# Two attention and expert layers on one core: where the first weights are split, when the first tiles run, and how the routing's table is laid out

## The chip, the cores and the metric

The kernel runs on one core of a Trainium2 chip, as one program. The metric is the device time of one execution in microseconds; the times below are a median of three runs. The engines of the core work side by side and meet by semaphores: TensorE (PE in the profile, with PEld for its weight loads), VectorE (DVE), ScalarE (ACT), GpSimd (POOL), and SyncE (SP), which here issues most of the transfers. POOL issues the transfers that gather rows by an index.

## What is computed

16 sequences of 256 tokens with 128 features (4096 tokens, 32 token tiles of 128) go through two layers. Each layer is an attention with 16 heads and a mixture of 8 experts, both with a residual around a layer norm. The attentions differ (a has latent projections and rotary tables, b is the plain one); the experts' weights are the same in both layers.

```python
def ffn(x, gate_w, gate_b, w1, b1, w2, b2):      # x: 4096 x 128, E = 8, F = 512
    logits = x @ gate_w + gate_b
    topv, topi = top_k(logits, 2)
    topw = softmax(topv)
    routing = zeros_like(logits).at[arange(T)[:, None], topi].set(topw)
    for e in range(8):
        h = gelu(x @ w1[e] + b1[e])              # 128 -> 512
        acc += (h @ w2[e] + b2[e]) * routing[:, e, None]
    return acc

x = x + attention_a(layernorm(x), ...)
x = x + ffn(layernorm(x), ...)
x = x + attention_b(layernorm(x), ...)
x = x + ffn(layernorm(x), ...)
```

## The kernel before

The work is written out by hand for each engine, in the order in which that engine runs it: a Python function for every engine and stage (`attention_a`, `attention_b`, `experts`, and small ones for a step), and semaphores between them. Nothing is moved by a scheduler.

**Attention.** 64 units for each of a and b: eight chunks of two sequences, eight units in each (two heads). ACT takes the exponents (L1412), POOL masks them (L585), PE multiplies them with the values (L1750). In the last three chunks of a, DVE also routes the first 16 token tiles (`route_first`): it chooses two experts a token, ranks tokens, and builds one-hot tables, `lane_hot` (L1064, which of 128 lanes a token gets) and `block_hot` (L1051, L1054, in which block). PE multiplies these (`tokens_of`, L1682: 32 products, `lane_hot` stationary, `block_hot` moving), and the sum is a table that says which token stands in which slot (`sources`, L1075 to L1081). Attention b does it in the same way for layer 2.

**The end of an attention** (the epilogue) is a list of steps that every engine goes through: turn the last values back, `gate_t` and `gate` of chunk 6, `out_t` and `out` (the output projection, L1715), layer norm of chunk 7 (statistics on DVE, L763 to L772; the root on POOL, L577; xn on ACT, L1397), `gate_t` (PE L1693, copied by ACT L1407) and `gate` (L1725) of chunk 7, and DVE's choice of experts for the last tokens. Between these steps W1 is cut into halves for products of fp32 accuracy: ACT writes the high halves of all 8 experts (`highs`, L1450, 128x1024 each), DVE subtracts them for the low halves (`lows`, L1151). SP then copies the two halves of the first four tiles' experts, 256 KB each, from one place in SBUF to another (L541). PE turns the rows of the first two tiles (`first_tiles`: `turn_rows`, L1762) and makes the first up product (`up`, L1657 to L1659) ahead of `gate_t` of chunk 7.

**Experts.** Two expert slots a token and the padding of each expert's last tile make 39 tiles of 256 rows. POOL gathers a tile's rows in two transfers (`gather_rows`, L598) into a ring `xg` of `AHEAD` = 8 tiles. PE turns them (L1762), ACT takes the high half (L1431), DVE the low half (`split_rows`, L1144), PE makes the up product (L1657 to L1659) and, behind ACT's Gelu (L1443), the down product (L1977), DVE adds the bias (`finish`, L1305), and SP stores the rows (L561). The rows of b2 are loaded by SP (L553) when all tokens are attended, and DVE's split of tile 2 waits for it. The first nine tiles (`EARLY`) hold tokens of the first half alone, so they need no table of the second half. That second table is made while tiles 0 to 5 run: `route_second` gives DVE a piece behind `finish` of each tile, and at tile 6 (`TABLE_AT`) PE makes the table, DVE fills in the experts of the later tiles (`late_experts`, L1095 to L1104), writes `source`, and POOL's gathers of tile 9 may start.

Results come back by gathers too: `gather_results` (L707, 64 a layer, into a ring `got` of 16) and `add_expert_rows` (L1371, weighted, into X). From tile 32 on POOL puts two result gathers behind each tile's rows, 24 a layer (`RESULTS`). Of layer 1's other 40 the first eight come in chunk 0 of attention b (`gathers_at`, `adds_at`) and the rest in its later chunks. In layer 2 all 40 stand behind the last store.

Lines in this document without a word on it are those of the kernel before.

Of the kernel before, what the change touches and what calls it, by code (L numbers as in the profile page):

```python
# [18 lines left out]
P = 128  # L19
# [16 lines left out]
AHEAD = 8  # L36
BY_DMA = TILES
# [4 lines left out]
RESULTS_AT = FIRST_DONE + AHEAD + 1  # L42
ADDED_AT = FIRST_DONE + 5
RESULTS = 6 * CT
TABLE_AT = EARLY - 3
# [208 lines left out]
def gathers_at(unit):  # L254

    c, u = divmod(unit, UNITS)
    if c == 0:
        return (3, range(2 * u, 2 * u + 2)) if u < 4 else None
    return (c + 3, range(u, u + 1)) if c + 3 < NCH else None


def adds_at(unit):

    c, u = divmod(unit, UNITS)
    if c == 0:
        return (3, range(2 * u - 2, 2 * u)) if 1 <= u < 5 else None
# [30 lines left out]
def results_at(i):  # L297


    k = 2 * i  # L300
    return (k // (2 * CT), range(k % (2 * CT), k % (2 * CT) + 2)) if 0 <= k < RESULTS else None


def program(nc, x, c_attn_w, c_attn_b, q2l_w, q2l_b, kv2l_w, kv2l_b, l2o_w, l2o_b, wqk_w, wqk_b, cproj_w, cproj_b,
# [4 lines left out]
    normed_tiles = normed.rearrange("(t p) d -> p t d", p=P)  # L309
    rows_out = nc.dram_tensor("expert_rows", [TILES * ROWS, D], F32, kind="Internal").ap()  # L310

    with ExitStack() as ctx:  # L312
# [19 lines left out]
        W1 = sb("W1", [P, E * F])  # L332
# [8 lines left out]
        scratch2 = sb("scratch2", [1, 1])  # L341
        mark = sb("mark", [1, 8])
# [73 lines left out]
        block_hot = sb("block_hot", [P, 2, BLOCKS, NH], F16)  # L416
        with ExitStack() as hot:
            lane_hot = sb("lane_hot", [P, 2, P, NH], F16, hot)
# [32 lines left out]
        with ExitStack() as moe:  # L451
            xg = sb("xg", [P, AHEAD, RB, D], F32, moe)
            xg_hi = sb("xg_hi", [P, 2, ROWS], F32R, moe)
# [4 lines left out]
            sb("kept_free", [P, 800], F32, moe)  # L458
            every_hi = sb("every_hi", [P, E * F], F32R, moe)
            every_lo = sb("every_lo", [P, E * F], F32R, moe)  # L460
            w1_hi = sb("w1_hi", [P, 4, F], F32R, moe)
            w1_lo = sb("w1_lo", [P, 4, F], F32R, moe)
# [29 lines left out]
            "turned", "turned_hi", "split", "high", "low", "staged", *(f"sent{r}" for r in range(4)), "up_ready", "gelu_ready",  # L492
            "down_ready", "bias_ready", "y_ready", "stored0", "stored1", "stored2", "stored3",
            "got_used")} for n in "12"}
        rows_landed = [sem(f"rows{r}") for r in range(AHEAD)]
        got_landed = [sem(f"got{k}") for k in range(RING)]
# [10 lines left out]
        def _(sp):  # L507
# [19 lines left out]
            for n, e_ in (("a", "1"), ("b", "2")):  # L527
# [7 lines left out]
                def weights(i):  # L535
# [4 lines left out]
                    for ring, every in ((w1_hi, every_hi), (w1_lo, every_lo)):  # L540
                        sp.dma_start(ring[:, i % 4, :].bitcast(F32), every[:, bass.ds(e * F, F)].bitcast(F32)).then_inc(me[f"sent{i % 4}"], 16)  # L541
# [1492 lines left out]
```

## Time and profile before

| | before |
|---|---|
| time, median of three runs (lowest, highest) | 1215.72 us (1206.48, 1219.13) |
| the profiled execution, its span | 1214.67 us, 1212.9 us |
| mean granted clock of PE | 0.901 |
| PE busy | 1030.9 us (85%) |
| PE's weight loads | 799.0 us (66%) |
| POOL busy | 757.6 us (62%) |
| DVE busy | 753.0 us (62%) |
| ACT busy | 651.5 us (54%) |
| moved by DMA | 86.91 MB, 72 GB/s on average |

1.77 us of the profiled execution lie outside its span. Attention a ends with its last value product at 450.0 us of the span, the experts of layer 1 with their last down product at 627.9, attention b at 979.05, and the experts of layer 2 near 1153. A busy share is a mean over these stages: PE's 85% is 100% in one stage and nothing in the tail, so what a step costs has to be read in the stage where it stands. The granted clock tells which of two levels PE had: 1.00 is 2.4 GHz and 0.50 is 1.2 GHz. An idle time in a row stands behind the operation, with what ended it; "issue" means that the profile shows nothing that the engine waited for.

### The profile page before, as it was taken

The numbers are of one execution on the slowest core, as the hardware profiler recorded it, in microseconds if no ns is written. First come the engines' busy times: TensorE is split into PE (matmuls) and PEld (weight loads), VectorE is DVE, ScalarE is ACT, GpSimd is POOL, SyncE is SP. The second block draws the span as 40 slices with busy tenths as digits, with TensorE's granted clock in tenths as the row PEclk, the third lists the DMA queues.
The fourth block names the chain that finished last, engine by engine and source line by source line (L and its number), as shares of the span: only waits on it lengthen the run. The fifth ranks groups of instructions, "written<-read, shape, count | busy, mean of one in ns | idle before, by whom it ended". The sixth has DMA issues, their size and how long they took to land. (4 is left out here: it accounts for less than half of the span.)

```text
span 1212.9 us, 29831 instructions
## 1 busy us (share of the span) xinstructions
PE 1030.9 (85%) x11227; PEld 799.0 (66%) x11227; DVE 753.0 (62%) x1852; ACT 651.5 (54%) x1191; POOL 757.6 (62%) x824
## 2 busy tenths in 40 slices
PE   4899999999988985899977899999988958999900
PEld 3666767676665665899974566666655647999900
DVE  5878878788989943622345677777767545322332
ACT  1376676777755543355554667667754334455500
POOL 2688888888866745076745477676533261576665
PEclk9899999999998885899997999999987658999955
DMA  9000000000000004377830000000000024577632
GB/s 259 2 2 2 2 11 11 2 11 11 3 11 2 10 13 136 115 241 246 239 119 14 6 17 23 23 17 23 10 10 1 10 78 170 168 243 243 196 96 69
DMA packets 78733, 86.91 MB, mean 72 GB/s; under 512 B 16066, under 2 KB 50754, under 8 KB 78594
## 3 DMA queue, kind: packets, MB, share of 16 engines
q1 hardware_dynamic: 67154, 64.79, 15.9%
q0 software_dynamic: 9088, 18.63, 6.6%
q8 instruction: 93, 1.52, 0.6%
q10 hardware_dynamic: 2352, 1.58, 0.5%
q14 instruction: 46, 0.38, 0.1%
HBM read 27.56 MB, written 16.52 MB: 36 GB/s over the span
## 5 line engine op out<-in xcount | busy, mean ns | idle before, releaser
L1412 ACT ACTIVATE PT<-PS 128x768 f32<-128x768 f32 x256 | 207.1, 809 | 135.2 <-PE PS L1918 81.1
L585 POOL TENSOR_SCALAR_AFFINE_SELECT PT<-PT 128x512 f32<-128x512 f32 x256 | 179.2, 700 | 140.6 <-ACT PT L1412 140.1
L598 POOL DMA_INDIRECT xg<-normed,source x156 | 149.3, 957 | 116.3 <-DVE source L1081 69.5
L1443 ACT ACTIVATE hid<-PS,b_cols 128x256 f32<-128x256 f32 x312 | 122.4, 475 | 94.2 <-PE PS L1659 93.1
L1977 PE MATMUL PS<-W,hid 128*128 x1248 | 154.8, 278 | 1.5 <-ACT hid L1443 1.4
L707 POOL DMA_INDIRECT got<-expert_rows,slot_of x128 | 121.9, 953 | 49.1 <-issue 33.8
L1977 PEld LDWEIGHTS PS<-W,hid 128*128 128x128 f32 x1248 | 148.8, 195 | 2.2 <-issue 2.1
L1305 DVE TENSOR_TENSOR y_rows<-PS,b_rows 128x256 f32<-128x256 f32 x78 | 33.1, 424 | 154.8 <-PE PS L1977 137.0
L1750 PE MATMUL PS<-PT,v_aug 128*32 128x256 f32 (+1 forms) x2048 | 117.9, 351 | 2.1 <-POOL PT L585 1.8
L1657 PE MATMUL PS<-xg_hi,w_hi 128*128 128x256 f32 x312 | 98.1, 314 | 24.2 <-DMA w_lo<-every_lo 17.1
L1732 PE MATMUL PS<-causal_b,ident_b 128*128 128x256 bf16 x512 | 104.1, 288 | 15.6 <-DVE q_aug L1252 15.0
L625 POOL TENSOR_TENSOR straight<-whole,C 128x512 f32<-128x512 f32 x64 | 83.0, 1297 | 17.3 <-ACT whole L1472 17.3
L1658 PE MATMUL PS<-xg_hi,w_lo 128*128 128x256 f32 x312 | 91.1, 292 | 0.0
L1659 PE MATMUL PS<-xg_lo,w_hi 128*128 128x256 f32 x312 | 91.1, 292 | 0.0
L943 DVE TENSOR_REDUCE M<-PS 128x2 f32<-128x512 f32 x128 | 87.2, 681 | 0.0
L1750 PEld LDWEIGHTS PS<-PT,v_aug 128*32 128x32 f32 x2048 | 56.0, 114 | 41.9 <-issue 11.3
L942 DVE TENSOR_REDUCE M<-PS 128x2 f32<-128x256 f32 x128 | 54.0, 422 | 43.6 <-PE PS L1821 42.8
L1739 PE MATMUL PS<-C,M 128*128 128x128 f32 x256 | 58.1, 310 | 26.5 <-DVE M L943 14.7
L1657 PEld LDWEIGHTS PS<-xg_hi,w_hi 128*128 128x128 f32 x312 | 62.1, 199 | 26.3 <-issue 17.8
L1732 PEld LDWEIGHTS PS<-causal_b,ident_b 128*128 128x128 bf16 x512 | 41.3, 101 | 57.1 <-DVE q_aug L1252 31.6
L935 DVE TENSOR_REDUCE M<-PS 128x4 f32<-128x1024 f32 x64 | 77.8, 1216 | 0.0
L674 POOL TENSOR_TENSOR ks<-whole,minus 128x512 fp32r<-128x512 f32 x32 | 40.7, 1272 | 52.7 <-ACT minus L1548 52.7
(300 smaller groups left out, 3022.6 us busy)
## 6 DMA issues: line engine op xcount, KB each, us to landing
w_hi<-every_hi SPq DMA_DIRECT2D x78, 256.0 KB
w_lo<-every_lo SPq DMA_DIRECT2D x78, 256.0 KB
expert_rows<-y_rows SPq DMA_DIRECT2D x78, 128.0 KB
normed<-xn SPq DMA_DIRECT2D x16, 256.0 KB, 2.3
xg<-normed,source POOLq DMA_INDIRECT x156
W<-in_L_ffn_w_dram SPq DMA_DIRECT2D x1, 2048.0 KB, 13.8
got<-expert_rows,slot_of POOLq DMA_INDIRECT x128, 2.7
out_dram<-X SPq DMA_DIRECT2D x8, 256.0 KB, 2.5
```

The costliest lines, as they stand in the source:

```text
L585: nc.gpsimd.affine_select(out=diagonals, in_=diagonals, pattern=[[0, 4], [1, P]], compare_op=ALU.is_ge, fill=0.0, base=0, channel_multipli ...
L598: nc.gpsimd.indirect_dma_start(out=xg[:, i % AHEAD, b_, :], out_offset=None, in_=normed if i >= EARLY else normed[0:NH * P, :], in_offset= ...
L707: nc.gpsimd.indirect_dma_start(out=got[:, at, :], out_offset=None, in_=rows_out if c >= RESULTS // (2 * CT) else rows_out[0:FIRST_DONE * R ...
L943: ins = v.tensor_reduce(M[:, 1, cols], PS[:, banks, P:3 * P], AX, ALU.max, negate=True)
L1412: s.activation(PT[:, unit % 2, pair, :, :, :], PS[:, 4:6, 0:3 * P].rearrange("p h (a q) -> p a h q", q=P), ACT.Exp).then_inc(m["exp_done"], 1)
L1443: ins = s.activation(hid[:, r % 2, k, :], h_bank[r % 2][k // 2][:, k % 2 * ROWS:(k % 2 + 1) * ROWS], ACT.Gelu, bias=b1_cols[:, bass.ds(e * ...
L1657: t_.matmul(o, w_hi, x_hi, start=start, stop=False, skip_group_check=True)
L1658: t_.matmul(o, w_lo, x_hi, start=False, stop=False, skip_group_check=True)
L1659: return t_.matmul(o, w_hi, x_lo, start=False, stop=True, skip_group_check=True)
L1732: t_.matmul(diagonal, ident_b[:, :], causal_b[:, :].unsqueeze(1).broadcast_to([P, 2, P]), start=True, stop=False, skip_group_check=True)
L1750: ins = t_.matmul(bank[6][j * L:(j + 1) * L, at + kb * P:at + S], v_aug[:, unit // UNITS % 2, 2 * b_ + kb, g * G + j, :], PT[:, unit % 2, ...
L1977: ins = t_.matmul(y_bank[r % 2][:, b_ * P:(b_ + 1) * P], hid[:, r % 2, k, b_ * P:(b_ + 1) * P], W2[:, bass.ds(e * F + k * D, D)], start=(k ...
```

## The change

Five things are changed.

1. **W1's halves.** They are made once, in chunks 1 to 4 of attention a: ACT writes the high half of one expert (`high_half`, 128x512) at units 8, 12, to 36, DVE the low half a unit later (`low_half`), and SP stores both in DRAM (`keep_halves`, 16 transfers of 256 KB, tensor `halves_w1`). `highs` and `lows` are gone from both epilogues. A tile's weights are one load of 512 KB from DRAM into `w1_ring`. SP issues the first four ahead of keeping the normed rows of chunks 6 and 7.
2. **First tiles among the epilogue's steps.** `turn_rows(0)` stands behind `gate_t` of chunk 6, `turn_rows(1)` behind `out_t`, both up products behind `out`. ACT loads Gelu's table by a dummy and does Gelu of tile 0 ahead of xn of chunk 7. DVE splits tile 0 behind `gate` of chunk 6 and tile 1 behind the statistics.
3. **Second routing packed.** `route_second(i)` comes ahead of `finish(i)` and its pieces are cut anew; PE makes the table at tile 5, behind the up product of tile 6, in one of the banks of the down products. `late_experts` now stands directly ahead of `sources`.
4. **Rings and results.** `xg` has 12 tiles. POOL issues all remaining rows and behind them 32 result gathers; DVE adds three a tile from tile 28 (`adds_in`). So chunk 0 of attention b has no result gathers left, and layer 2 has 32 behind the last store. The roots for attention b's first layer norms stand among the result gathers.
5. **Lanes side by side.** `lane_hot` is laid out by token tile, then lane (it was lane, then tile): the lanes of a tile lie side by side for PE, and DVE's writes go 256 bytes apart.

PE at the end of attention a, from the gate of chunk 6 to the first up product. `C,xg` are `turn_rows`, `C,Y` is `out_t`, `a_out_w,y_t` is `out`, `xg_hi,w...` the up product. Before:

```order
L1725 MATMUL PS<-gate,gate_in 128x8 [waits a_freed_act]
L1725 MATMUL PS<-gate,gate_in 128x8 x3
L1711 MATMUL PS<-C,Y 128x128 [waits a_freed_dve]
L1711 MATMUL PS<-C,Y 128x128 x3
L1715 MATMUL PS<-a_out_w,y_t 128x128 [waits a_freed_act]
L1715 MATMUL PS<-a_out_w,y_t 128x128 x3
L1762 MATMUL PS<-C,xg 128x128 [waits rows0,m1_slots_ready]
L1762 MATMUL PS<-C,xg 128x128
L1762 MATMUL PS<-C,xg 128x128 [waits rows1]
L1762 MATMUL PS<-C,xg 128x128
L1657 MATMUL PS<-xg_hi,w_hi 128x256 [waits m1_sent0,m1_split]
```

Now, at the same rows of PE's program:

```order
L1767 MATMUL PS<-C,xg 128x128 [waits rows0,m1_slots_ready]
L1767 MATMUL PS<-C,xg 128x128
L1730 MATMUL PS<-gate,gate_in 128x8 [waits a_freed_act]
L1730 MATMUL PS<-gate,gate_in 128x8 x3
L1716 MATMUL PS<-C,Y 128x128 [waits a_freed_dve]
L1716 MATMUL PS<-C,Y 128x128 x3
L1767 MATMUL PS<-C,xg 128x128 [waits rows1]
L1767 MATMUL PS<-C,xg 128x128
L1720 MATMUL PS<-a_out_w,y_t 128x128 [waits a_freed_act]
L1720 MATMUL PS<-a_out_w,y_t 128x128 x3
L1662 MATMUL PS<-xg_hi,w_ring 128x256 [waits sent0,m1_split,experts_loaded]
```

The two turns have moved from behind `out` to places ahead of it, and the up product waits for its own load (`sent0`) where it waited for the two copies.

DVE in the experts, from the tile whose `finish` is followed by `lane_hot` to the next tiles. `xg_lo` is `split_rows`, `y_rows` is `finish`. Before:

```order
L1305 TENSOR_TENSOR y_rows<-PS,b_rows 128x256
L1064 TENSOR_TENSOR lane_hot<-lane_no,lane_f 128x1024 x4
L1051 TENSOR_TENSOR block_hot<-block_no,block_f 128x1248
L1054 TENSOR_TENSOR block_hot<-block_hot,token_no 128x1248 [waits dve_own]
L1144 TENSOR_TENSOR xg_lo<-PS,xg_hi 128x256 [waits m1_turned_hi]
L1138 TENSOR_LOAD expert_of
L1138 ISA x2
L1305 ISA [waits m1_down_ready,m1_stored0]
L1305 TENSOR_TENSOR y_rows<-PS,b_rows 128x256
L1051 TENSOR_TENSOR block_hot<-block_no,block_f 128x1248
L1054 TENSOR_TENSOR block_hot<-block_hot,token_no 128x1248 [waits dve_own]
L1144 TENSOR_TENSOR xg_lo<-PS,xg_hi 128x256 [waits m1_turned_hi]
```

Now:

```order
L1065 SCALAR_TENSOR_TENSOR lane_f<-block_f,slot_f 128x2x16 [waits dve_own]
L1084 TENSOR_TENSOR lane_hot<-lane_no,lane_f 128x64x16 [waits dve_own]
L1084 TENSOR_TENSOR lane_hot<-lane_no,lane_f 128x64x16
L1161 TENSOR_LOAD expert_of
L1161 ISA x2
L1311 ISA [waits m1_down_ready]
L1311 TENSOR_TENSOR y_rows<-PS,b_rows 128x256
L1167 TENSOR_TENSOR xg_lo<-PS,xg_hi 128x256 [waits m1_turned_hi]
L1071 TENSOR_TENSOR block_hot<-block_no,block_f 128x1248
L1074 TENSOR_TENSOR block_hot<-block_hot,token_no 128x1248 [waits dve_own]
L1084 TENSOR_TENSOR lane_hot<-lane_no,lane_f 128x64x16 x2
L1161 TENSOR_LOAD expert_of
```

The table's parts have moved ahead of `finish` and in part one tile sooner, and the four `lane_hot` instructions write the new layout.

POOL near the end of the experts of layer 1. `xg` are a tile's rows, `got` the results, `rstd` and `shift` the root for attention b. Before, from the first result gather on:

```order
L707 DMA got<-expert_rows,slot_of 128x128 [waits m1_stored2,m1_stored3,m1_stored1,m1_stored0]
L707 DMA got<-expert_rows,slot_of 128x128
L598 DMA xg<-normed,source 128x128 [waits m1_turned]
L598 DMA xg<-normed,source 128x128
L707 DMA got<-expert_rows,slot_of 128x128 x2
```

Now, from the last gather of rows on:

```order
L621 DMA xg<-normed,source 128x128
L730 DMA got<-expert_rows,slot_of 128x128 [waits m1_stored2,m1_stored3,m1_stored1,m1_stored0]
L730 DMA got<-expert_rows,slot_of 128x128 x15
L600 TENSOR_TENSOR rstd<-var_eps,neg_half 128x4 [waits b_var_ready]
L602 TENSOR_TENSOR shift<-neg_mean,rstd 128x4 [waits b_root_ready]
L730 DMA got<-expert_rows,slot_of 128x128 [waits m1_got_used] x8
```

The result gathers stood between the rows of the last tiles; now they follow all of them in one run, with a root after 16 and another after 24.

The diff, cut to its core:

```diff
-AHEAD = 8
+AHEAD = 12
-RESULTS_AT = FIRST_DONE + AHEAD + 1
 ADDED_AT = FIRST_DONE + 5
-RESULTS = 6 * CT
-TABLE_AT = EARLY - 3
+ADDS = 3
+RESULTS = 8 * CT
+TABLE_AT = 5
+SPLIT_AT = UNITS
...
+def adds_in(i):
+    k = ADDS * (i - ADDED_AT)
+    end = RESULTS if i == TILES - 1 else min(k + ADDS, RESULTS)
+    return range(k, end) if i >= ADDED_AT else range(0)
+def split_at(unit):
+    e, r = divmod(unit - SPLIT_AT, 4)
+    return e if r == 0 and 0 <= e < E else None
...
-            lane_hot = sb("lane_hot", [P, 2, P, NH], F16, hot)
+            lane_hot = sb("lane_hot", [P, 2, NH, P], F16, hot)
...
-                    for ring, every in ((w1_hi, every_hi), (w1_lo, every_lo)):
-                        sp.dma_start(ring[:, i % 4, :].bitcast(F32), every[:, bass.ds(e * F, F)].bitcast(F32)).then_inc(me[f"sent{i % 4}"], 16)
+                    sp.dma_start(w1_ring[:, i % 4, :, :].bitcast(F32), halves_w1[bass.ds(e * P, P), :, :]).then_inc(sent[i % 4], 16)
...
+                    if n == "a" and c < E // 2:
+                        keep_halves(2 * c)
+                        keep_halves(2 * c + 1)
                     keep(c, gate_norm_b(c))
                 sp.wait_ge(me["slots_ready"], 1)
-                sp.wait_ge(me["low"], E // 2)
...
                 for i in range(4):
                     weights(i)
-                keep(NCH - 1, gate_norm_b(NCH - 1))
+                for c in range(NCH - 2, NCH):
+                    keep(c, gate_norm_b(c))
...
                     gather_rows(m, i)
...
-                    if i >= RESULTS_AT:
-                        gather_results(n, *results_at(i - RESULTS_AT))
...
+                for c in range(RESULTS // (2 * CT)):
+                    gather_results(n, c)
+                    if n == "1" and c in (1, 2):
+                        root(att_sems["b"], c, c - 1)
...
-                    v.tensor_tensor(lane_hot[:, k, lanes_, :], lane_no[:, lanes_, :], lane_f[:, k, at].unsqueeze(1).broadcast_to([P, P // 2, NH]),
+                    v.tensor_tensor(lane_hot[:, k, :, lanes_].rearrange("p t l -> p l t"), lane_no[:, lanes_, :], lane_f[:, k, at].unsqueeze(1).broadcast_to([P, P // 2, NH]),
...
+            def low_half(e):
+                dve.wait_ge(high, e + 1)
+                cols = W1[:, e * F:(e + 1) * F]
+                v.tensor_tensor(cols.bitcast(F32R), cols, w1_hi[:, e % 2, :].bitcast(F32), ALU.subtract).then_inc(low, 1)
...
+                    if i <= TABLE_AT:
+                        route_second(i)
                     finish(i)
-                    if i < TABLE_AT:
-                        route_second(i)
-                    if i >= ADDED_AT:
-                        add_expert_rows(n, *results_at(i - ADDED_AT), False)
+                    add_results(n, adds_in(i))
...
+            def high_half(e):
...
+                s.activation(w1_hi[:, e % 2, :], W1[:, e * F:(e + 1) * F], ACT.Copy).then_inc(high, 1)
+            def last_chunk(n, m, st):
+                me = moe_sems["1" if n == "a" else "2"]
+                turned_high(me, 1)
+                s.activation(scratch3[:, :], C[0:1, 0:1], ACT.Gelu)
                 act.wait_ge(b1_loaded, 16)
+                gelu(me, 0)
+                normal(n, st.c, gate_norm_b(st.c), st.c, range(CT), 1 if n == "b" else 0)
...
-            def first_tiles(m):
-                pe.wait_ge(m["slots_ready"], 1)
-                for i in range(2):
-                    turn_rows(m, i)
-                up(m, 0)
+            def first_tiles(m, s):
+                if (s.kind, s.c) == ("gate_t", NCH - 2):
+                    pe.wait_ge(m["slots_ready"], 1)
+                    turn_rows(m, 0)
+                elif s.kind == "out_t":
+                    turn_rows(m, 1)
+                elif s.kind == "out":
+                    pe.wait_ge(experts_loaded, 32)
+                    up(m, 0)
+                    up(m, 1)
```

## Rows read from the trace of the kernel before

**Rows 1.** Busy us by stretch: length, PE, PEld, DVE, ACT, POOL, granted clock, DMA

```profile
193.10:240.80 47.70, 47.38 (x705) 33.51 (x705) 38.41 (x93) 33.62 (x58) 40.66 (x42) 1.00 0.03 8
338.00:400.00 62.00, 55.62 (x795) 38.82 (x794) 55.38 (x118) 35.85 (x59) 41.94 (x42) 0.94 0.02 6
446.00:482.00 36.00, 21.02 (x113) 17.26 (x112) 15.01 (x52) 14.27 (x26) 21.88 (x22) 0.50 0.33 106
486.08:504.68 18.60, 16.25 (x135) 15.72 (x136) 14.89 (x46) 7.82 (x20) 0.00 (x0) 1.00 0.44 154
520.00:588.00 68.00, 68.00 (x597) 68.00 (x596) 17.54 (x44) 39.11 (x100) 48.45 (x53) 1.00 0.76 238
```

**Rows 2.** Timeline, end of attention a: start, us, engine, line, idle before and its end

```profile
453.41 1.11 PE L1693 MATMUL PS<-C,xn 128*128 128x128 f32 x4 [1.48 <-ACT xn L1397]
...
458.72 2.07 PE L1715 MATMUL PS<-a_out_w,y_t 128*128 128x128 f32 x8 [0.69 <-ACT y_t L1407]
...
465.48 1.65 ACT L1397 ACTIVATE xn<-X,shift,rstd 128x128 f32<-128x128 f32 x4 [3.41 <-POOL shift L579]
...
470.21 0.55 PE L1657 MATMUL PS<-xg_hi,w_hi 128*128 128x256 f32 x1 [8.56 <-DMA w_lo<-every_lo]
...
472.90 1.05 PE L1693 MATMUL PS<-C,xn 128*128 128x128 f32 x4
...
476.72 1.85 PE L1725 MATMUL PS<-gate,gate_in 128*128 128x8 f32 x8 [2.76 <-ACT gate_in L1407]
...
486.08 0.42 DVE L1144 TENSOR_TENSOR xg_lo<-PS,xg_hi 128x256 fp32r<-128x256 f32 x1 [4.20 <-issue]
```

**Rows 3.** Timeline, both tables of layer 1 and the first gathers behind the second

```profile
428.74 3.15 PE L1682 MATMUL PS<-block_hot,lane_hot 128*128 128x46 f16 x32
...
506.17 4.95 PE L1682 MATMUL PS<-block_hot,lane_hot 128*128 128x78 f16 x32
...
512.40 0.19 DVE L1081 CAST source<-table 128x60 int32<-128x60 f32 x1
...
514.10 0.94 POOL L598 DMA_INDIRECT xg<-normed,source  x1 [0.31 <-issue]
...
518.02 0.44 PE L1762 MATMUL PS<-C,xg 128*128 128x128 f32 x2 [1.11 <-DMA xg<-normed,source]
```

**Rows 4.** Timeline, end of attention b and layer 2's source table

```profile
981.82 1.92 POOL L598 DMA_INDIRECT xg<-normed,source  x1 [0.30 <-issue]
...
984.05 0.94 POOL L598 DMA_INDIRECT xg<-normed,source  x1 [0.30 <-issue]
...
986.72 2.06 PE L1715 MATMUL PS<-b_out_w,y_t 128*128 128x128 f32 x8
...
1004.67 1.84 PE L1725 MATMUL PS<-gate,gate_in 128*128 128x8 f32 x8 [2.75 <-ACT gate_in L1407]
...
1014.25 0.42 DVE L1144 TENSOR_TENSOR xg_lo<-PS,xg_hi 128x256 fp32r<-128x256 f32 x1 [4.42 <-issue]
...
1039.90 0.19 DVE L1081 CAST source<-table 128x60 int32<-128x60 f32 x1
```

**Rows 5.** Three lines by themselves: count, shortest/median/longest ns, first and last start

```profile
L1450 ACT ACTIVATE every_hi<-W x8: 1045/1047/1049, 450.6 to 986.6; 128x1024 fp32r<-128x1024 f32 x8
...
L1151 DVE TENSOR_TENSOR every_lo<-W,every_hi x8: 1214/1216/1219, 452.7 to 992.1; 128x1024 fp32r<-128x1024 f32 x8
...
L1064 DVE TENSOR_TENSOR lane_hot<-lane_no,lane_f x16: 681/685/1779, 396.1 to 1027.7; 128x1024 f16<-128x1024 f16 x16
```

**Rows 6.** Groups of instructions in 1156:1213, the tail: count, busy us, mean ns, idle before

```profile
L1371 DVE SCALAR_TENSOR_TENSOR X<-got,weight,X 128x128 f32<-128x128 f32 x40 | 14.1, 352 | 37.6 <-DMA got<-expert_rows,slot_of 37.6
```

**Rows 7.** Timeline, POOL's first and last result gather of the tail

```profile
1156.60 0.94 POOL L707 DMA_INDIRECT got<-expert_rows,slot_of  x1 [6.95 <-issue]
...
1205.26 0.94 POOL L707 DMA_INDIRECT got<-expert_rows,slot_of  x1 [0.30 <-issue]
```

**Rows 8.** Waits of PE in 646:672, the start of attention b: us, times, longest

```profile
PE PS L1732 <- DVE q_aug L1252: 3.9, 2, 3.0
```

More of the change, by code:

```diff
@@ L35 @@
 NH = NT // 2
-AHEAD = 8
-BY_DMA = TILES
+AHEAD = 12
 RING = 4 * CT
@@ L256, in gathers_at @@
     c, u = divmod(unit, UNITS)
[L257 to L259 removed]
+    return (c + 3, range(u, u + 1)) if c and c + 3 < NCH else None
 def adds_at(unit):
@@ L491, in program @@
             "gap_ready", "exp_ready", "mask_ready", "rank_ready", "rank_copied", "hots_ready", "table_ready", "table_copied", "slots_ready",
-            "turned", "turned_hi", "split", "high", "low", "staged", *(f"sent{r}" for r in range(4)), "up_ready", "gelu_ready",
+            "turned", "turned_hi", "split", "up_ready", "gelu_ready",
             "down_ready", "bias_ready", "y_ready", "stored0", "stored1", "stored2", "stored3",
@@ L495, in program @@
         rows_landed = [sem(f"rows{r}") for r in range(AHEAD)]
+        high, low, low_kept = sem("high"), sem("low"), sem("low_kept")
+        high_kept = [sem(f"high_kept{r}") for r in range(2)]
+        sent = [sem(f"sent{r}") for r in range(4)]
         got_landed = [sem(f"got{k}") for k in range(RING)]
@@ L610, in early_rows @@
             def early_rows(n):
-                for i in range(4, AHEAD):
+                for i in range(4, EARLY):
                     gather_rows(moe_sems[n], i)
@@ L714, in experts @@
                 att = "a" if n == "1" else "b"
-                for i in range(AHEAD, TILES):
+                for i in range(EARLY, TILES):
                     if i == EARLY:
@@ L1128, in route_first @@
                 elif d in (11, 12):
+                    if d == 11:
+                        for r in range(2):
+                            dve.wait_ge(high_kept[r], 16 * E // 2)
                     lane_hots(0, d - 11)
@@ L1168, in close @@
                     closing(m, w, s, n == "a")
-                    if s.kind == "turn":
-                        dve.wait_ge(experts_loaded, 32)
-                        lows(me, 0)
-                        lows(me, 1)
+                    if s.kind == "gate" and s.c == NCH - 2:
+                        split_rows(me, 0)
                     if s.kind == "out":
@@ L1357, in experts, with add_results @@
-                for j in range(TILES - ADDED_AT, RESULTS // 2):
-                    add_expert_rows(n, *results_at(j), j == RESULTS // 2 - 1)
+                dve.wait_ge(m["got_used"], RESULTS)
                 weigh(1, m)
+            def add_results(n, rows):
+                for k in rows:
+                    add_expert_rows(n, k // (2 * CT), range(k % (2 * CT), k % (2 * CT) + 1), False)
             def add_expert_rows(n, c, rows, settle=True):
@@ L1681, in tokens_of @@
                     for t in range(NH):
-                        ins = t_.matmul(at, lane_hot[:, k, :, t], block_hot[:, k, 0:BLOCKS if h else FIRST_BLOCKS, t], start=(k + t == 0),
+                        ins = t_.matmul(at, lane_hot[:, k, t, :], block_hot[:, k, 0:BLOCKS if h else FIRST_BLOCKS, t], start=(k + t == 0),
                                         stop=(k == 1 and t == NH - 1), skip_group_check=True)
```

165 lines of the change are left out of this document (68 added, 97 removed).

## The prediction

> **What bounds the kernel now.** I first cut the span by stage and held PE's busy time against each stretch [rows 1]. In a chunk of attention a PE is busy 47.38 of 47.70 us, DVE 38.41, ACT 33.62: PE is the bound, and small work on ACT or DVE fits beside it. Later, where DVE also routes, DVE has 55.38 of 62.00 and PE 55.62: either can be late. In the steady tiles of the experts PE has no gap (68.00 of 68.00, granted 1.00). The weak place is the end of an attention, 21.02 of 36.00 us at a granted 0.50, which is 1.2 GHz.
>
> I then read that end in order of time [rows 2]. PE comes to the first up product at 470.21 after 8.56 us of idling on a half of W1 that was split, and copied, only here. The gate's transposes of the last chunk stand behind that product (472.90), the gate behind them (476.72), and DVE's split of tile 2 at 486.08 waits 4.20 us more, for the b2 load that SP issues when all tokens are attended. From 486.08 to the source table at 512.40 all hangs on DVE's routing and the table on PE [rows 3]; tile 9's gathers start behind it. The second layer has the same shape [rows 4]. At the end of the run PE is idle and POOL issues 40 gathers, one each 1.25 us [rows 7].
>
> **The change, step by step** (against the profiled run's own 1214.67 us, 1.05 below the median).
>
> Halves in attention a. Eight ACT copies and eight DVE subtractions of 512 columns, 0.52 and 0.61 us by half the rows for 1024 [rows 5], come one in four units; SP's 16 stores meet queues that carry 8 GB/s [rows 1]. PE's work hides them: +0.5. Without that cover they cost 8 x 1.13 = 9, so 0 to +10. One weight load of 512 KB for two of 256 moves the same bytes at a DMA share of 0.76: no price.
>
> lane_hot turned round. DVE now writes 2-byte elements 256 bytes apart; no row shows that. Bounds for 1024 elements are 0.685 us, the contiguous form's median, and 1.779, its slowest; between them lies the fp32 subtraction with 1.216 [rows 5]. I take 1.216, since the new writes, like fp32, no longer lie two to a word: +0.53 for each of the line's 16. Four stand in attention a where DVE is as full as PE, 2.1 us; four in attention b, hidden if DVE has room there, 2.1 if not. With POOL's masks beside them I take +3 for both (0 to +5). Four stand in each layer's second routing, counted below. The Trainium skill, VectorE: DVE Perf Modes, section Mode 2×_1P, gives two results a cycle only to 16-bit operands whose step is one, and so speaks against this edit: by it the write falls to twice 0.685, 1.37 us, and those 2.1 would be 2.7. On PE lane_hot is the stationary side and becomes contiguous, but the 32 products take 3.15 us for 46 moving columns and 4.95 for 78 [rows 3], 68 and 63 ns a column, and the moving side stays as it was: 0, at best −3 a table.
>
> End of attention a. Without ACT's split, xn of chunk 6 no longer comes late: the 1.48 us of idle before its transposes [rows 2] go, say −1.4. Two turns of rows (0.44 at 518.02 [rows 3], say 0.53 each at this clock) now stand ahead of the output product, which so starts 0.4 before 458.72; X, statistics and xn move with it, and the last xn is done at 466.7, not 467.1. The two up products, 2.7 us each (470.21 to 472.90), run inside that wait, from 460.4 to 465.8. The transposes end at 467.1, their copy takes 0.6, and the gate starts at 467.7 for 476.72: −9.0. Choosing and the b2 load stay behind it, so 486.08 becomes 477.1. If the first weights or the second split are late, 3 of it are lost: −6 to −10.
>
> End of attention b. Here the gathers of the first tiles have only started, and they are late next. The fourth starts at 984.05 behind one of 1.92 us that ran beside DVE's big subtraction [rows 4]; without that it starts at 983.1. From a gather's start to PE's turn of it 3.92 us pass (514.10 to 518.02 [rows 3]), so the second turn starts at 987.0 and, with turn (0.5) and gate (1.9) ahead of it, the output product at 989.4 for 986.72. In the first layer xn starts 4.69 us after that product ends (460.79 to 465.48) and takes 1.65: here it ends at 997.8, with the up products done at 997. The gate starts at 998.7 for 1004.67: −6.0 (−3 to −8).
>
> From DVE's split to the table. Before, 26.3 us. Of the 18.6 to the last block_hot DVE is busy 14.89 [rows 1]; packing takes 2.4 of its gaps, the slower lane_hots add 2.1: 18.3. PE's table, 4.95, now stands right behind it, the six table operations take 1.4: 24.7, so −1.6. In layer 2 the distance was 25.65 [rows 4]: −1.0. Bounds −3 and 0 each.
>
> Tiles 9 to 38. POOL issues 60 row gathers as fast as the ring of 12 allows, then 32 result gathers. At the tail's 1.2486 us (1156.60 to 1205.26 in 39 steps [rows 7]) that is 115 us from the table, where PE's tiles took as long (512.40 to about 628): even, with two roots among them. The last adds so come about 2.8 later than before, counted from the table: +2.8 (0 to +5). Queued on DVE behind a late add is the split of a tile two ahead, and PE waits for that; the cover is about 1 us.
>
> Chunk 0 of attention b loses eight gathers and eight adds. PE waits 3.9 us for q_aug in its first units [rows 8], behind such adds and statistics on DVE: −4 (−1 to −6).
>
> Tail. 32 gathers for 40 save 8 x 1.2486 = 10. finish(38) now stands behind three adds on DVE, so the tail starts near 118.1 after the table for 116.7 (1039.90 to 1156.60): −8.6 (−10 to −6).
>
> Sum: 0.5 + 3 − 9.0 − 6.0 − 1.6 − 1.0 + 2.8 − 4 − 8.6 = −23.9, or 1190.8. Predicted: 1191.
>
> **The rivals.** A, DVE stalls PE. Three adds a tile wait for gathers that take 3.75 us where a tile takes 3.43; over the ten tiles from 28 on that is 3.2, about 3.5 a layer with the finish queued behind: 1191 + 7 = 1198. For it: the thin cover. Against: PE needs as long as POOL anyway, so the adds are seldom far behind.
>
> B, attention a grows by the uncovered halves, 9: 1200. For it: they queue ahead of the reductions that PE waits for, and DVE is full later. Against: 38.41 of 47.70.
>
> C, on the other side: gathers slow down. The 92 of each layer decide when it ends; at +0.13 us each (1.38 apart) the gain of 23.9 is gone, at +0.20 the time is 1228. The mechanism would be an add on DVE holding up the gather beside it: 64 such adds of 0.352 [rows 6] give 22, or 1213. For it: the one gather of 1.92 [rows 4]. Against: in the tail adds run between all 40 gathers, and their starts stay 1.25 apart. The Trainium skill, SBUF — State Buffer, section Who interferes with whom, has a rule of this kind: a DVE instruction with two SBUF inputs contends with a GpSimd instruction that reads SBUF. The tail's even starts don't show it for these adds.
>
> D, better: the table quickens too (−1.3 a layer), epilogues, start of attention b and tail reach their bounds: 0.5 + 1 − 10 − 8 − 3 − 3 + 1 − 6 − 10 = −37.5, 1177.
>
> E, the change doesn't do what it says: the up products still wait, for weight loads that SP issues late or that land behind its stores. Both epilogues' 15 are lost: 1206.
>
> **How the numbers follow.** The forecast, with a range of its own of 1184 to 1196, has 0.5; A 0.13, B 0.09, C 0.09, D 0.15, E 0.04. About 1% (12 us) is what a measurement of this kernel can tell from no change. Faster, under 1203.5: the forecast, A, B and D, 0.87. Same, to 1228: E and two thirds of C, 0.10. Slower, the rest of C: 0.03. The range 1176 to 1206 takes in all but C and the outer edges of the others.
>
> **What would show it.** Right: no 8.6 us of waiting for W1 at either end; gates 9 and 6 us sooner, counted from the last value product; lane_hot near 1.2 us; attention a's chunks still 47.7; the last of the 32 result gathers 115 us behind the table; a tail of 32 gathers at 1.25. Wrong: gathers over 1.3 us apart beside adds, PE waits on xg_lo in tiles 28 to 38, a longer chunk in attention a, or lane_hot above 1.8.

## The result, and the profile after

| | before | the change |
|---|---|---|
| median of 4 runs (lowest, highest) | 1217.43 us (1206.48, 1222.27) | 1252.62 us (1246.41, 1265.91) |
| ratio, 95% interval | | 1.0285 (1.019 to 1.038) |
| profiled execution, its span | 1214.67, 1212.9 us | 1265.91, 1264.2 us |
| PE, DVE, POOL busy | 1030.9, 753.0, 757.6 us | 1048.7, 807.0, 782.5 us |

The kernel became slower by 2.85% (1.9 to 3.8), some 35 us, where 24 us of gain were forecast. The profiled execution of the change is a slow one, 13 us above its median. By the starts of the exponents 4 of these are in chunk 6 of attention a (61.6 us at a mean granted clock of 0.86, before 57.4 at 0.94) and 7 in chunk 7 (72.8 us at 0.68, where the kernel before with this layout alone takes 65.9 at 0.82), so distances are also read in other kernels' executions below.

First the stretches that answer [rows 1], in the same columns (length, PE, PEld, DVE, ACT, POOL, granted clock, DMA share, GB/s). The kernel is the changed one; the window from 520 begins here within the routing, and the last row is the stretch in which DVE routes the first half of the tokens:

```profile
193.10:240.80 47.70, 47.37 (x710) 33.51 (x708) 39.67 (x93) 34.56 (x59) 41.38 (x42) 1.00 0.09 30
520.00:588.00 68.00, 62.10 (x491) 60.88 (x491) 29.44 (x56) 29.35 (x75) 36.13 (x39) 0.89 0.63 187
395.00:447.00 52.00, 38.13 (x431) 25.32 (x428) 47.40 (x61) 20.37 (x34) 41.43 (x26) 0.70 0.02 6
```

The halves of W1 cost attention a nothing: DVE and ACT have about 1 us more to do, PE is as busy as it was. But from 395 to 447 DVE is busy for 47.40 of 52 us and PE for 38.13, at a granted 0.70. The line that answers the last of [rows 5], the two lane_hot pairs in that stretch by the timeline, and what lane_hot is in the routing of layer 1 (the groups of 499.8 to 540):

```profile
L1084 DVE TENSOR_TENSOR lane_hot<-lane_no,lane_f x16: 4699/4854/5641, 401.0 to 1082.9; 128x1024 f16<-128x1024 f16 x16
...
401.04 9.95 DVE L1084 TENSOR_TENSOR lane_hot<-lane_no,lane_f 128x1024 f16<-128x1024 f16 x2
...
415.02 10.00 DVE L1084 TENSOR_TENSOR lane_hot<-lane_no,lane_f 128x1024 f16<-128x1024 f16 x2
...
L1084 DVE TENSOR_TENSOR lane_hot<-lane_no,lane_f 128x1024 f16<-128x1024 f16 x4 | 18.6, 4830 | 0.0
```

An instruction takes 4.85 us where it took 0.685, seven times as long. While DVE writes the first pair, PE runs out of work, and its granted clock, 1.00 until then, is 0.50 from 410 to 435 (before, it was 0.64 and 0.68 from 402 to 412 and 1.00 behind that). The same columns in steps of 5 us, the first three:

```profile
400.00:405.00 5.00, 4.92 (x79) 3.03 (x78) 4.96 (x3) 2.62 (x4) 4.31 (x2) 1.00 0.00 0
405.00:410.00 5.00, 0.00 (x0) 0.00 (x0) 5.00 (x2) 1.33 (x2) 5.00 (x2) 0.81 0.00 0
410.00:415.00 5.00, 1.24 (x8) 0.77 (x12) 4.97 (x9) 0.38 (x1) 4.49 (x4) 0.50 0.00 0
```

So a part of the price in attention a is PE's own work at the lower clock. PE's waits in 395 to 470 and in 499 to 545 (total in us, times, longest) show for whom it stands:

```profile
PE PS L1744 <- DVE M L963: 13.5, 3, 8.8
...
PE PS L1662 <- DVE xg_lo L1167: 15.9, 3, 7.0
```

In attention a PE waits for the maxima that DVE reduces behind lane_hot, in the experts for the low half of a tile's rows. The end of attention a answers [rows 2]:

```profile
482.09 2.07 PE L1720 MATMUL PS<-a_out_w,y_t 128*128 128x128 f32 x8 [0.26 <-ACT y_t L1412]
...
483.81 0.56 PE L1662 MATMUL PS<-xg_hi,w_ring 128*128 128x256 f32 x1
...
491.51 1.03 PE L1730 MATMUL PS<-gate,gate_in 128*128 128x8 f32 x8 [0.78 <-ACT gate_in L1412]
...
499.82 0.42 DVE L1167 TENSOR_TENSOR xg_lo<-PS,xg_hi 128x256 fp32r<-128x256 f32 x1 [3.97 <-issue]
```

The up product follows the output product without a wait, and the gate starts 16.6 us after the last value product (474.95) where it started 26.7 after it. So the epilogue did what was forecast, and lane_hot hid it.

### The profile page after: what moved, and what is told of

Read it like the earlier page. It is cut to its first block and busy times, and to the rows that moved or that the text cites. A ratio compares the mean times of both kernels' runs of the same rounds, so it can differ in the third digit from the quotient of the medians.

```text
span 1264.2 us, 29763 instructions
## 1 busy us (share of the span) xinstructions
PE 1048.7 (83%) x11227; PEld 809.0 (64%) x11227; DVE 807.0 (64%) x1845; ACT 648.5 (51%) x1193; POOL 782.5 (62%) x824
## 5 line engine op out<-in xcount | busy, mean ns | idle before, releaser
L608 POOL TENSOR_SCALAR_AFFINE_SELECT PT<-PT 128x512 f32<-128x512 f32 x256 | 192.7, 753 | 159.8 <-ACT PT L1417 159.5
L1983 PE MATMUL PS<-W,hid 128*128 x1248 | 159.6, 283 | 0.1
L1983 PEld LDWEIGHTS PS<-W,hid 128*128 128x128 f32 x1248 | 153.7, 200 | 0.6 <-issue 0.5
L1662 PE MATMUL PS<-xg_hi,w_ring 128*128 128x256 f32 x312 | 100.1, 321 | 41.2 <-DVE xg_lo L1167 34.9
L1737 PE MATMUL PS<-causal_b,ident_b 128*128 128x256 bf16 x512 | 107.0, 294 | 28.4 <-DVE q_aug L1260 27.9
L1664 PE MATMUL PS<-xg_lo,w_ring 128*128 128x256 f32 x312 | 92.9, 298 | 0.0
L1662 PEld LDWEIGHTS PS<-xg_hi,w_ring 128*128 128x128 f32 x312 | 64.3, 206 | 44.5 <-DVE xg_lo L1167 37.7
L1663 PE MATMUL PS<-xg_hi,w_ring 128*128 128x256 f32 x312 | 92.7, 297 | 0.0
L1376 DVE SCALAR_TENSOR_TENSOR X<-got,weight,X 128x128 f32<-128x128 f32 x128 | 45.5, 365 | 48.5 <-DMA got<-expert_rows,slot_of 46.7
```

What stands on the lines that cost most here:

```text
L608: nc.gpsimd.affine_select(out=diagonals, in_=diagonals, pattern=[[0, 4], [1, P]], compare_op=ALU.is_ge, fill=0.0, base=0, channel_multipli ...
L1662: t_.matmul(o, w_hi, x_hi, start=start, stop=False, skip_group_check=True)
L1663: t_.matmul(o, w_lo, x_hi, start=False, stop=False, skip_group_check=True)
L1664: return t_.matmul(o, w_hi, x_lo, start=False, stop=True, skip_group_check=True)
L1737: t_.matmul(diagonal, ident_b[:, :], causal_b[:, :].unsqueeze(1).broadcast_to([P, 2, P]), start=True, stop=False, skip_group_check=True)
L1983: ins = t_.matmul(y_bank[r % 2][:, b_ * P:(b_ + 1) * P], hid[:, r % 2, k, b_ * P:(b_ + 1) * P], W2[:, bass.ds(e * F + k * D, D)], start=(k ...
```

## The experiments

Times are medians; ratios go against the kernel before in the same session.

**lane_hot as before, the rest of the change kept.**

```diff
-lane_hot = sb("lane_hot", [P, 2, NH, P], F16, hot)
+lane_hot = sb("lane_hot", [P, 2, P, NH], F16, hot)
-v.tensor_tensor(lane_hot[:, k, :, lanes_].rearrange("p t l -> p l t"), ...
+v.tensor_tensor(lane_hot[:, k, lanes_, :], ...
...
```

> The changed kernel with lane_hot laid out as before (lane, then token tile), everything else of the change kept. In the changed kernel's profile a lane_hot instruction takes 4.85 us at the median where it took 0.685, and 16 of them are in the run. Theory 1, all of the loss is there: DVE has 16 x 4.2 = 67 us more, four at each of four places, of which about 15 us a place reach the end; without it the other parts give what was forecast for them, 1214.7 - 23.9 - 3 - 4 = 1184, so 1179 to 1192. Theory 2, another part loses too (weights from DRAM, results in one run, gathers that slow down), and the four places have slack that eats much of the 67: 1200 to 1225.

1199.45 us, 0.987 (0.979 to 0.995): some 50 us less than the change (1.0285 for 0.987, in two sessions), and yet 15 more than theory 1 gave. lane_hot is the main loss, and something else is missing too. Some 6 us of this profiled execution are chunk 6 of attention a (63.6 us at a granted 0.83, where the run with spread padding below, with the same code there, takes 57.5 at 0.91), so that part is no edit's. A part of the rest is found below.

**lane_hot's layout alone, in the kernel before.**

> The kernel before with the new layout of lane_hot alone. Theory 1: 16 x 4.2 = 67 us of DVE, less the slack at four places (a DVE gap or two of some 2 us in each): 1217 + 50 to 65 = 1267 to 1282. Theory 2: 1225 to 1245. If the forecast's 1.2 us a piece had been right, 1221.

1278.59 us, 1.054 (1.047 to 1.061). In its profile the stretches with a group of four grew by 12.8 (first lane_hot to the last value product of a), 18.0 and 17.7 (split of tile 2 to the table) and 12.1 us (first lane_hot to the last value product of b): 60.6, where the two profiled spans lie 59.6 us apart. PE's waits in 498 to 545:

```profile
PE PS L1657 <- DVE xg_lo L1144: 18.9, 2, 17.4
```

Theory 1 holds for the layout. Alone it costs 65 us by the medians, in the change some 50. In the packed routing the instructions stand in two pairs with a tile's split between them (PE waits 15.9 in three parts, not 17.4 at once), and the way from the split to the table is 16.1 and 15.4 us longer than with lane_hot as before; that explains some 4 of the 15 us between 65 and 50, and the rest is not traced.

**DVE's loops turned**, so that the result is written side by side and the lane numbers are read 32 bytes apart.

```diff
-v.tensor_tensor(lane_hot[:, k, :, lanes_].rearrange("p t l -> p l t"), lane_no[:, lanes_, :], lane_f[:, k, at].unsqueeze(1)...
+v.tensor_tensor(lane_hot[:, k, :, lanes_], lane_no[:, lanes_, :].rearrange("p l t -> p t l"), lane_f[:, k, at].unsqueeze(2)...
```

> The changed kernel, new layout kept, with DVE's loops turned: token tile outside and lane inside, so that lane_hot is written side by side and the constant lane numbers are read 32 bytes apart instead. Theory A, the price is of the write (2-byte elements written one by one to far places): an instruction takes 0.7 to 1.4 us, the whole 1184 to 1195. Theory B, any 2-byte operand that isn't side by side costs it, read or written: 4 to 5 us, 1240 to 1255.

1210.21 us, 0.9955 (0.992 to 0.999). **Both big operands in order**, lane_no laid out by token tile as well:

> As the run with the loops turned, and the lane numbers are laid out by token tile too, so that both big operands go element by element; the third, one number for 64 lanes, is read with a step of zero. Theory A: 0.69 us if the step of zero is no hindrance, 1.2 if the instruction then makes one result at a time; the whole 1182 to 1190. Theory B: 0.69 to 1.2, the same. If it takes 4 us here too, the price is of the operand that stands still, and both theories fall.

1203.98 us, 0.988 (0.982 to 0.995). The line of lane_hot in the one and in the other:

```profile
L1084 DVE TENSOR_TENSOR lane_hot<-lane_no,lane_f x16: 1979/2030/2996, 391.4 to 1028.2; 128x1024 f16<-128x1024 f16 x16
```

```profile
L1084 DVE TENSOR_TENSOR lane_hot<-lane_no,lane_f x16: 1214/1220/2305, 395.1 to 1023.4; 128x1024 f16<-128x1024 f16 x16
```

A strided read costs too, 2.03 us, but less than half of the write's 4.85; in order, with one operand standing still, it is 1.22, the figure that I had put down for the write. Neither theory was right in its size, and both whole times lie 14 us or more above theory A's. With lane_hot contiguous for PE its weight loads fell from a median of 148 ns to 118, yet a table of 78 columns took 4.73 to 4.77 us for 5.0: the layout had 0.25 us a table to give.

**The price of a step, by itself**: 20 comparisons of 512 elements on DVE behind the last add, with nothing else running on POOL. The remarks behind the code are not in the kernel.

```diff
+own.then(v.tensor_tensor(every(h16, 8), src, src, ALU.is_equal))      # 2-byte results, one in 8 places
+own.then(v.tensor_tensor(across(h16, 16, 128), s3, s3, ALU.is_equal))  # the new layout's 256 bytes
...
```

> The run with lane_hot laid out as before and, on DVE behind the last add, 20 comparisons of 512 elements each, every one with its own step in the result or in one operand (its results are not used); the whole is some 25 us longer. For the strided write of 1024 elements 4.85 us were measured, 4.7 ns an element. Theory A, a 2-byte result written alone into a word costs it: all 2-byte writes with a step above one take 2.4 us, 4-byte writes at any step 0.6. Theory B, the distance costs it: writes stay at 0.6 us while steps are below 16 or 32 bytes and rise beyond, 2-byte and 4-byte alike, up to 2.4 at 256 bytes; reads rise less (2.03 us for 1024 at 32 bytes). Theory C, only the large step of 256 bytes is dear, since it comes back to the same place of the memory: 272 bytes is then much cheaper.

2-byte results 2, 4, 8, 16, 32 and 256 bytes apart, each on a line of its own in this order (shortest, median and longest ns are one instruction's):

```profile
L1400 DVE TENSOR_TENSOR kept_free<-lane_no x1: 425/425/425, 1205.1 to 1205.1; 128x512 f16<-128x512 f16 x1
...
L1401 DVE TENSOR_TENSOR kept_free<-lane_no x1: 731/731/731, 1205.5 to 1205.5; 128x512 f16<-128x512 f16 x1
...
L1402 DVE TENSOR_TENSOR kept_free<-lane_no x1: 1295/1295/1295, 1206.3 to 1206.3; 128x512 f16<-128x512 f16 x1
...
L1403 DVE TENSOR_TENSOR kept_free<-lane_no x1: 2423/2423/2423, 1207.6 to 1207.6; 128x512 f16<-128x512 f16 x1
...
L1404 DVE TENSOR_TENSOR kept_free<-lane_no x1: 2296/2296/2296, 1210.1 to 1210.1; 128x512 f16<-128x512 f16 x1
...
L1410 DVE TENSOR_TENSOR kept_free<-lane_no x1: 2432/2432/2432, 1219.8 to 1219.8; 128x512 f16<-128x512 f16 x1
```

4-byte results 4, 8, 16 and 256 bytes apart, then a 2-byte operand read 4, 8 and 16 bytes apart:

```profile
L1412 DVE TENSOR_TENSOR kept_free<-lane_no x1: 691/691/691, 1224.7 to 1224.7; 128x512 f32<-128x512 f16 x1
...
L1413 DVE TENSOR_TENSOR kept_free<-lane_no x1: 692/692/692, 1225.4 to 1225.4; 128x512 f32<-128x512 f16 x1
...
L1414 DVE TENSOR_TENSOR kept_free<-lane_no x1: 1060/1060/1060, 1226.2 to 1226.2; 128x512 f32<-128x512 f16 x1
...
L1416 DVE TENSOR_TENSOR kept_free<-lane_no x1: 1018/1018/1018, 1228.4 to 1228.4; 128x512 f32<-128x512 f16 x1
...
L1417 DVE TENSOR_TENSOR kept_free<-kept_free,lane_no x1: 693/693/693, 1229.4 to 1229.4; 128x512 f16<-128x512 f16 x1
...
L1418 DVE TENSOR_TENSOR kept_free<-kept_free,lane_no x1: 691/691/691, 1230.1 to 1230.1; 128x512 f16<-128x512 f16 x1
...
L1419 DVE TENSOR_TENSOR kept_free<-kept_free,lane_no x1: 1055/1055/1055, 1230.9 to 1230.9; 128x512 f16<-128x512 f16 x1
```

Theory C is out: 272 bytes take 2.42 us as 256 do. The price of 2-byte results nearly doubles with each doubling of the step up to 16 bytes and then stays. Neither A nor B alone gives that: A had 2.4 us at every step, B no price below 16 bytes and the same for 4-byte results. Against the operand in order, 4-byte results pay 1.5 times from 16 bytes on (1.060 for 0.691), reads 2.5 times (1.055 for 0.425), 2-byte results 5.7 times. 2.42 us for 512 is 4.7 ns an element, as in the kernel (4.85 for 1024). The Trainium skill, SBUF — State Buffer, section Door 1: The DMA port swizzle, speaks of lines of 16 bytes that need at least two hits each, and of a penalty for each access that crosses to a new one. Reads and 4-byte results agree with the two hits (the step from 4 to 8 bytes costs nothing, the one to 16 does), but not with the free steps that the Trainium skill gives there, 4 fp32 or 8 bf16 elements, which are these 16 bytes. 2-byte results agree with neither: at 8 bytes, two a line, they already take 1.295 for 0.425.

**The adds from tile 30**, and the roots for attention b behind 24 and 32 result gathers, with lane_hot as before.

```diff
-ADDED_AT = FIRST_DONE + 5
+ADDED_AT = FIRST_DONE + 7
-if n == "1" and c in (1, 2):
-    root(att_sems["b"], c, c - 1)
+if n == "1" and c in (2, 3):
+    root(att_sems["b"], c - 1, c - 2)
```

> The run with lane_hot laid out as before, and the result adds begin at tile 30 instead of 28, the two roots for attention b stand behind 24 and 32 result gathers instead of 16 and 24. In that run DVE stands 4.67 us at its first add, PE then waits for DVE's split, POOL waits 3.44 and 0.59 us for the statistics before the roots, and from the split of tile 2 to the last finish it takes 145.9 and 142.3 us where the kernel before takes 142.1 and 139.2. Theory 1, these waits are only badly placed: both distances fall by about 3, attention b starts 3 sooner, the whole is 1193 (1188 to 1196). Theory 2, POOL's 92 gathers (115 us) bound the layer wherever the adds stand: the distances stay, 1199.

1196.08 us, 0.983 (0.978 to 0.987). The distances from the split to the last finish stay, 145.4 and 142.6 us. DVE no longer waits at tile 28, and PE now loses the same time at tile 30 by a wait that stands under "issue" (layer 2, timeline):

```profile
1115.86 0.35 PE L1662 MATMUL PS<-xg_hi,w_ring 128*128 128x256 f32 x1 [2.08 <-issue]
```

Theory 2 has the outcome, but not its reason: POOL isn't late here. SP had issued that tile's weights some 10 us before, so most likely their transfer is late.

**Rings and results as before** (ring of 8, 24 results between the rows, eight gathers in chunk 0 of b), lane_hot as before.

> The run with lane_hot laid out as before, and the ring of 8, the 24 result gathers between the rows, the two adds a tile and the eight gathers in chunk 0 of attention b as in the kernel before: the change without its fourth part (and without the layout). Theory 1, the results in one run cost the experts what was lost there and give it back outside: split to last finish returns to 142 and 139 us; attention b's first exponents come 6 us sooner after the split, its chunk 0 is 4.6 longer, the stretch behind the split of layer 2 is 6 longer (198.7 for 192.6): together 1204. Theory 2, the packed routing costs that time: the distances stay at 145.9 and 142.3, and the whole is 1208 to 1212.

1194.85 us, 0.9825 (0.977 to 0.988): no worse than with the fourth part. The distances to the last finish are 140.6 and 137.9 us, 1.4 less than in the kernel before; this run can't tell the packed routing's share in that from the single load of the weights. So the results in one run cost 5.2 and 4.4 us in the experts, and 7.8 to attention b's first exponents (166.3 us after the split for 158.5); they give 4.7 in chunk 0 of b (43.5 for 48.2) and 9.2 behind the last finish (50.3 for 59.5). The costs thus eat most of the gain.

**The first tiles behind the output product**, as in the kernel before, halves from DRAM, lane_hot as before.

> The run with lane_hot laid out as before, and the first tiles where the kernel before has them (both turns behind the output product, one up product ahead of the last gate transposes, the other in the experts; ACT's first Gelu behind xn): halves from DRAM without the second part of the change. That run takes 25.4 and 29.9 us from the last value product to the split of tile 2, the kernel before 36.0 and 35.2. Theory 1, the halves made early give nearly all of it: 27 to 28 us in layer 1 (Gelu's table load now stands ahead of the gate's copy), 29 to 30 in layer 2, where the output product needn't wait for late gathers; 1200 to 1202. Theory 2, the order gives it: 32 to 34 in both, 1208 to 1212.

1194.30 us, 0.982 (0.977 to 0.988). From the last value product to the split it takes 27.3 us in layer 1 and 26.8 in layer 2 (36.0 and 35.2 before, 25.4 and 29.9 with the new order). Theory 1 holds: the early halves give 8 to 9 us an epilogue; the order gives 2 more in layer 1 and loses 3 in layer 2, where the output product stands behind turns that wait for gathers. The whole times of the last two runs lie 6 to 9 us under what was expected from 1199.45, a median of four runs from 1193 to 1208; the distances decide here, not these medians.

**Padding that reads different rows.** What was late in the experts shows in the transfers. With lane_hot as before, the columns of the windows again, around the first result gather of layer 1 (573.87):

```profile
568.00:572.00 4.00, 4.00 (x37) 4.00 (x37) 0.85 (x2) 2.54 (x8) 3.09 (x4) 1.00 0.94 73
...
580.00:584.00 4.00, 2.03 (x17) 2.06 (x18) 0.00 (x0) 0.26 (x1) 2.98 (x4) 1.00 0.82 155
584.00:588.00 4.00, 2.64 (x23) 2.40 (x22) 2.34 (x7) 1.70 (x5) 3.09 (x4) 1.00 1.05 380
...
584.44 0.35 DVE L1376 SCALAR_TENSOR_TENSOR X<-got,weight,X 128x128 f32<-128x128 f32 x1 [4.67 <-DMA got<-expert_rows,slot_of]
```

The DMA engines are nearly full at 73 GB/s and then move 380: they are held, and catch up. The first result is added 10.6 us after its gather's start. It begins at the last rows, ahead of any result; and the last tiles are padding, which the table points at row 0 throughout.

```diff
-own.then(v.tensor_scalar(table2[:, 1, :], table2[:, 0, :], -1.0, 0.0, ALU.add, ALU.max))
+own.then(v.tensor_scalar(table2[:, 1, :], table2[:, 0, :], 0.0, con("token_no")[:, 0:1], ALU.is_equal, ALU.mult))
+own.then(v.scalar_tensor_tensor(table2[:, 1, :], table2[:, 0, :], -1.0, table2[:, 1, :], ALU.add, ALU.max))
```

> The run with lane_hot laid out as before, and the slots that hold no token gather different rows (row 1 to 128 by their lane) instead of row 0 all of them; two table operations more. By counting the reference's choices layer 1 fills 35 of the 39 tiles and layer 2 37, so the last 8 and 4 row gathers read one row of 512 bytes 128 times each. In the run with lane_hot as before the transfers move 50 to 200 GB/s for some 14 us from 69.5 us behind layer 1's table on (and 8 us in layer 2), then 390 GB/s; the first result lands 10 us behind its issue; PE loses 3.7 us at tiles 29 and 30 of layer 2. The kernel before issues those gathers one pair in 5 us, the changed one back to back. Theory 1, the padding's one row is the cause: no dip, the first result lands within 4 us, the loss in tiles 29 and 30 is under 1 us, split to last finish 142 and 139 us (145.9 and 142.3), the whole 1192 (1188 to 1195). Theory 2, the run of 16 result gathers collides with the stores and weight loads: the dip and the stalls stay, 1198 to 1200.

1189.28 us, 0.975 (0.970 to 0.981). Two of the same stretches:

```profile
568.00:572.00 4.00, 4.00 (x37) 4.00 (x37) 0.85 (x2) 2.54 (x8) 2.92 (x4) 1.00 0.78 244
...
580.00:584.00 4.00, 4.00 (x38) 4.00 (x37) 2.22 (x8) 2.29 (x6) 3.09 (x4) 1.00 0.78 254
```

The queue of the gathers from 560 to 640 (packets, MB, share of the 16 engines' time), first with one row for all padding, then spread:

```profile
q0 software_dynamic: 1440, 2.95, 24.1%
```

```profile
q0 software_dynamic: 1442, 2.95, 12.6%
```

As many packets and bytes take half the time, so the gathers themselves were slow, and not only in the way of others as in theory 2. The dip is gone, and the loss at tiles 29 and 30 of layer 2 (5.41 and 5.17 us a tile) is too: 3.41 each. Split to last finish is 144.6 and 139.8 us; theory 1 holds, though layer 1 keeps 2.5 of its loss, PE waiting 3.1 for DVE's split behind adds and statistics. By the distances the spreading gives 4.0 us (1.5 from the split to attention b's first exponents, 2.5 in layer 2), where the medians of the two sessions lie 10 apart; what the other 6 are is not shown. **The same in the kernel before:**

> The kernel before with the padding slots reading different rows. Its padding gathers are 5 us apart in pairs and its trace shows no dip, so theory 1 and theory 2 both expect no change: 1217, within 3 us.

1216.90 us, 1.001 (0.999 to 1.004). There the padding's gathers lie 5 us apart in pairs, and one row for all costs nothing.

**What paid, and the later adds, together**: lane_hot as before, spread padding, adds from tile 30 with the later roots, the first tiles of layer 2 behind its output product.

> The run with lane_hot laid out as before, with the padding spread, the adds from tile 30 and the roots behind 24 and 32 gathers, and the first tiles of layer 2 behind its output product (26.8 us to the split of tile 2 for 29.9). Theory 1: 1199.5 less 3.5 and 3.7 in the experts, less 3 at the start of attention b, less 3 at the end of attention b: 1186 (1182 to 1190). Theory 2: 1193.

1179.50 us, 0.970 (0.966 to 0.974), faster than both kernels and under theory 1's range. Split to last finish is 139.3 and 138.1 us, to attention b's first exponents 161.6 (160.3 before), and from the last value product to the split 25.1 and 26.2. The later adds, which gave nothing alone, go with 5.2 us less in layer 1's experts here (139.3 for 144.6).

## Why the prediction was wrong

- **lane_hot turned round: the step that failed.** I priced the strided write at 1.216 us between bounds of 0.685 and 1.779, "since the new writes, like fp32, no longer lie two to a word". It takes 4.85. The upper bound was the slowest contiguous instruction of the same line, which says nothing of a step; the fp32 row was of contiguous results. So nothing in the trace bounded the price from above. Instead of 3 in the attentions and 2.1 in each table it cost, alone, 12.8 + 12.1 there and 18.0 + 17.7 in the tables. That it changes nothing on PE was right within 0.25 us a table.
- **The rule of the Trainium skill, VectorE: DVE Perf Modes, section Mode 2×_1P**, gave 1.37 us: the direction, not the size. If the loss of that mode costs what the run in order shows, 1.22 for 0.685 with one operand at a step of zero, the other 3.6 us are the step's.
- **Halves in attention a**: right. 0.0 for +0.5; the chunks are as long as before.
- **End of attention a**: right, for −9.0: in the kernels with the new order the gate came 9.5 to 10.2 us and the split 10.1 to 11.4 us sooner after the last value product, with the b2 load exposed as foreseen (3.97 of idling). **End of attention b**: −5.3 for −6.0, and the gathers are late next, as foreseen; the run with the old order shows that this edit lost 3 us there.
- **Split to table**: in the change this distance grew by 13.7 and 14.1 us. With lane_hot as before it fell by 2.4 and 1.3; the forecast of −1.6 and −1.0 held +2.1 for lane_hot, so without that it was −3.7 and −3.1, and packing gave about half. It was worth little: to the last finish 1.4 us a layer are left where the results stand as before.
- **Tiles 9 to 38**: +2.8 was too little. Without the layout, attention b's first exponents came 6.0 us later after the split; the table's gain and this term together were to be +1.2. I had the pitch of the gathers right (1.25 throughout) and took their landing for granted; the padding's held them up, which is 1.5 of the 6.0, and with the later adds and roots too 4.7 of it are gone (161.6 for 166.3). The last of layer 1's 32 result gathers stands 121 us behind the table for 115, since POOL waits for the statistics before the roots (in layer 2 it is 114.4). The fear behind rival C, gathers that slow down, thus had another cause than the adds, and it hit the landing, not the issue. Rival A, DVE stalling PE behind late adds, is a part of what one then sees at tile 28.
- **Chunk 0 of attention b**: −4.6 for −4, partly by luck: PE's granted clock there was 0.94 for 0.89, and with the later roots the chunk takes 48.5 us without a gather in it, at 0.78. Over the whole of attention b some 1.4 us are left, since chunk 7 takes 51.3 us at 0.53 for 48.5 at 0.61. **Tail**: 32 gathers at 1.25 as forecast, but it starts 4 us later behind the table than it did; from the split of layer 2 to the end −6.1 us without the layout, for −9.6.
- **The range** of 1176 to 1206 left out the cause that decided: an operation that the trace did not show had been given an end. An instruction above 1.8 us stood among the signs of being wrong, but no rival had it. With lane_hot as before the change gives 1199.45, within that range, but the forecast without its 7 us for lane_hot is 1184: 15 us short. By that run's distances 6.9 of these lie between the split and attention b's first exponents and 5.6 between the split of layer 2 and the end; spreading the padding gives back 4.0, and not all of the rest is traced to a cause. That 1189.28 with the padding spread is near 1191 is luck.

## What to carry to other kernels

When a layout is turned for one engine, price the other engine's writes in the new order by a probe or leave the term open upwards: a contiguous row, or the slowest of its kind, is no bound for a step. Let DVE write in order and put the step into a read, if it must be somewhere, and see first whether the engine it is meant for is bound by that operand at all. And let padding that is gathered point at different rows: here eight gathers in a row that all read one row held up the stores and the results behind them.

## What the runs showed of the hardware

- DVE's 2-byte results, 512 of them: 0.425 us side by side, 0.731 at 4 bytes, 1.295 at 8, 2.423 at 16 and 2.30 to 2.44 at 32 to 272. 4-byte results, and 2-byte operands read, at 4 and 8 bytes: 0.69; from 16 on 1.01 to 1.08.
- A DVE comparison with one operand that stands still and all others in order takes 1.220 us for 1024 2-byte elements, 0.685 where that operand too goes step by step.
- Eight gathers in a row of 128 times one row of 512 bytes: from 568 to 584 the DMA engines moved 73 to 184 GB/s in steps of 4 us, at a busy share of 0.82 to 1.10; spread over 128 rows they move 238 to 254 GB/s at 0.76 to 0.79. That the one address in memory is what serves them slowly is the likeliest reading of that run; it was not tried with another row or another buffer.
- Chunk 6 of attention a took 57.1 to 57.5 us at a mean granted clock of 0.91 to 0.94 in five profiled executions, and 61.6 us at 0.86, 63.6 at 0.83 and 66.7 at 0.75 in three others, with the same matmuls. Why the clock was lower in them stays open.
